# Denominator spread, scale sums, V weight loads and the seventh FFN1 item moved to other places in a fused transformer layer

### What does this kernel compute?

```python
# x: (2, 4096, 2048) f32; 16 query heads, 4 key/value heads of 128
q, k, v = LN(x) @ Wq, LN(x) @ Wk, LN(x) @ Wv          # rope on q and k
scores = 30 * tanh((q @ k.T + alibi) / sqrt(128) / 30)   # causal
x1 = x + softmax(scores) @ v @ Wo + bo
# FFN; each weight is made ternary in groups of 64 along its input axis
scale = clip(mean(abs(w_g)), 1e-8);  w_hat = clip(round(w_g / scale), -1, 1) * scale
gate, up = split(LN(x1) @ w_hat_gate_up.T)              # 2 x 8192
out = x1 + rms_norm(silu(gate) * up) @ w_hat_proj.T
```

### What does the change do?

V weights are loaded once tile 4 has landed (before: tile 3), with one semaphore for each quarter, and TensorE waits for each quarter as it comes to it. While the K/V loop fills (t below 0), ACT and DVE copy the transposed tile t+4 ahead of their other work on later tiles. The 64 sums of FFN2 weights run at the even blocks 12 to 138 instead of 0 to 126. A group's reciprocals are spread at m = n+3, behind `pe_pv` of block n+1, instead of at m = n+4 ahead of that of block n+2. In Wo, seven FFN1 items are quantised instead of six: the first ScalarE pass comes ahead of the loop, and each later step one iteration sooner.

```diff
@@ -379,10 +379,10 @@
         for i in range(4):
             g.dma_start(out=sb["wkb"][:, i * 2048:(i + 1) * 2048],
                         in_=ap["wk"][:, i * 2048:(i + 1) * 2048]).then_inc(s[f"wk_ld{i}"], 16)
-        g.wait_ge(s["xt_ld1"], 32)
+        g.wait_ge(s["xt_ld0"], 48)
         for i in range(4):
             g.dma_start(out=sb["wvb"][:, i * 2048:(i + 1) * 2048],
-                        in_=ap["wv"][:, i * 2048:(i + 1) * 2048]).then_inc(s["wv_ld"], 16)
+                        in_=ap["wv"][:, i * 2048:(i + 1) * 2048]).then_inc(s[f"wv_ld{i}"], 16)
 
     def lnfm_tile(self, t):
 
@@ -392,6 +392,8 @@
     def kv_act(self, a):
         s, sb, NT = self.s, self.sb, self.NT
         for t in range(-6, NT + 1 + self.VLAG):
+            if t < 0:
+                self.act_copies(a, t + 4)
             if 0 <= t + 5 < NT:
                 u = t + 5
                 b = 4 * (u % 2)
@@ -413,12 +415,8 @@
                     a.wait_ge(s["kro_t1"], t - 1)
                 a.activation(out=sb[f"kraw{t % 2}"][:], in_=self.k_bank[t % 2],
                              func=AF.Copy).then_inc(s["kro_raw"], 1)
-            if 0 <= t + 4 < NT:
-                u = t + 4
-                src = self.tp[0][:].rearrange("p (k n) -> p k n", n=128)
-                a.wait_ge(s["tp0"], u + 1)
-                a.copy(out=self.q_in_tile(u)[:, 0:8, :], in_=src[:, :, 0:32]).then_inc(s["qi_ev"], 1)
-                a.copy(out=self.lnfm_tile(u)[:, 0:8, :], in_=src).then_inc(s["tpe0"], 1)
+            if t >= 0:
+                self.act_copies(a, t + 4)
             if 0 <= t + 6 < NT:
                 u = t + 6
                 b = 4 * (u % 2)
@@ -428,6 +426,16 @@
                 a.wait_ge(s["ln_ln"], u + 1)
                 a.activation(out=sb["lsc"][:, b + 2:b + 3], in_=sb["lsc"][:, b + 1:b + 2], func=AF.Exp,
                              scale=-0.5).then_inc(s["ln_rs"], 1)
+
+    def act_copies(self, a, u):
+
+        s, sb = self.s, self.sb
+        if not 0 <= u < self.NT:
+            return
+        src = self.tp[0][:].rearrange("p (k n) -> p k n", n=128)
+        a.wait_ge(s["tp0"], u + 1)
+        a.copy(out=self.q_in_tile(u)[:, 0:8, :], in_=src[:, :, 0:32]).then_inc(s["qi_ev"], 1)
+        a.copy(out=self.lnfm_tile(u)[:, 0:8, :], in_=src).then_inc(s["tpe0"], 1)
 
     def q_in_tile(self, t):
 
@@ -466,11 +474,11 @@
                     tr.then_inc(s[f"tp{j}"], 1)
             if t >= self.VLAG:
                 n = t - self.VLAG
-                if n == 0:
-                    pe.wait_ge(s["wv_ld"], 64)
                 if n >= 2:
                     pe.wait_ge(s["v_ev"], n - 1)
                 for dc in range(16):
+                    if n == 0 and dc % 4 == 0:
+                        pe.wait_ge(s[f"wv_ld{dc // 4}"], 16)
                     mm = pe.matmul(self.v_bank[n % 2], self.lnfm_tile(n)[:, dc, :], sb["wvb"][:, dc * 512:(dc + 1) * 512],
                                    start=(dc == 0), stop=(dc == 15))
                 mm.then_inc(s["v_mm"], 1)
@@ -494,6 +502,8 @@
                 self.dve_rope(v, "kro_", n, sb[f"kraw{n % 2}"][:], self.r_bank[n % 2],
                               sb[f"csb{ch % 2}"][:], sb[f"ssb{ch % 2}"][:], sb["rt1"][:], sb["rt2"][:],
                               sb["kfm"][:, at:at + 512])
+            if t < 0:
+                self.dve_copies(v, t + 4)
             if 0 <= t + 6 < NT:
                 u = t + 6
                 b = 4 * (u % 2)
@@ -508,18 +518,24 @@
                 v.wait_ge(s["ln_mv"], u + 1)
                 v.tensor_scalar(sb["lsc"][:, b + 1:b + 2], sb["lsc"][:, b + 1:b + 2], LN_EPS, None,
                                 ALU.add).then_inc(s["ln_ve"], 1)
-            if 0 <= t + 4 < NT:
-                u = t + 4
-                src = self.tp[1][:].rearrange("p (k n) -> p k n", n=128)
-                v.wait_ge(s["tp1"], u + 1)
-                v.tensor_copy(out=self.q_in_tile(u)[:, 8:16, :], in_=src[:, :, 0:32]).then_inc(s["qi_ev"], 1)
-                v.tensor_copy(out=self.lnfm_tile(u)[:, 8:16, :], in_=src).then_inc(s["tpe1"], 1)
+            if t >= 0:
+                self.dve_copies(v, t + 4)
             if 0 <= t + 6 < NT:
                 u = t + 6
                 b = 4 * (u % 2)
                 v.wait_ge(s["ln_rs"], u + 1)
                 v.scalar_tensor_tensor(sb["lsc"][:, b + 3:b + 4], sb["lsc"][:, b:b + 1], -1.0,
                                        sb["lsc"][:, b + 2:b + 3], ALU.mult, ALU.mult).then_inc(s["ln_nb"], 1)
+
+    def dve_copies(self, v, u):
+
+        s, sb = self.s, self.sb
+        if not 0 <= u < self.NT:
+            return
+        src = self.tp[1][:].rearrange("p (k n) -> p k n", n=128)
+        v.wait_ge(s["tp1"], u + 1)
+        v.tensor_copy(out=self.q_in_tile(u)[:, 8:16, :], in_=src[:, :, 0:32]).then_inc(s["qi_ev"], 1)
+        v.tensor_copy(out=self.lnfm_tile(u)[:, 8:16, :], in_=src).then_inc(s["tpe1"], 1)
 
     def dve_rope(self, v, R, n, raw, rot, cos, sin, t1, t2, out):
 
@@ -633,6 +649,9 @@
 
     NBLK = 144
 
+
+    SUMS = list(range(12, 140, 2))
+
     def after_q(self, eng):
         eng.wait_ge(self.s["qro_out"], 32)
 
@@ -684,9 +703,9 @@
                 pe.wait_ge(s["tanh"], m + 1)
                 qk(*blocks[m + 1][:3])
             if m >= 2:
-                if m >= 4 and blocks[m - 4][4]:
-                    self.pe_spread(pe, blocks[m - 4][6])
                 self.pe_pv(pe, *blocks[m - 2])
+            if m >= 3 and m - 3 < self.NBLK - 1 and blocks[m - 3][4]:
+                self.pe_spread(pe, blocks[m - 3][6])
 
     def pe_pv(self, pe, k, g, b, first, last, n, hg):
         s, sb = self.s, self.sb
@@ -788,8 +807,8 @@
                 if hg:
                     v.wait_ge(s["rc_bc"], hg)
                 v.reciprocal(sb["rc_sb"][:], self.psS[:, 0:128]).then_inc(s["den_rc"], 1)
-                if n % 2 == 0 and n // 2 < self.n2:
-                    self.dve_scale_ahead(v, n // 2)
+                if n in self.SUMS:
+                    self.dve_scale_ahead(v, self.SUMS.index(n))
                 v.wait_ge(s["rc_bc"], hg + 1)
                 v.wait_ge(s["ctx_cp"], hg + 1)
                 out = (sb["ctxb"][:].rearrange("p (h n) -> p h n", n=1024)
@@ -797,8 +816,8 @@
                 v.tensor_tensor(out, sb["ctx_sb"][:].rearrange("p (h q) -> p h q", q=128),
                                 self.bc_bank.rearrange("p (h q) -> p h q", q=128),
                                 ALU.mult).then_inc(s["ctx"], 1)
-            if n % 2 == 0 and n // 2 < self.n2 and not last:
-                self.dve_scale_ahead(v, n // 2)
+            if n in self.SUMS and not last:
+                self.dve_scale_ahead(v, self.SUMS.index(n))
 
     def attn_pool(self, g):
 
@@ -916,10 +935,10 @@
             if kl:
                 self.pe_ln2_sums(pe, kl - 1, 0)
                 self.pe_ln2_sums(pe, kl - 1, 1)
-            if 2 <= kl < 16 and kl % 2 == 0:
-                self.pe_group_sum(pe, (kl - 2) // 2)
-            if 1 <= kl < 15 and kl % 2 == 1:
-                self.pe_group_parts(pe, (kl - 1) // 2)
+            if kl < 14 and kl % 2 == 1:
+                self.pe_group_sum(pe, kl // 2)
+            if kl < 14 and kl % 2 == 0:
+                self.pe_group_parts(pe, kl // 2)
         self.pe_ln2_sums(pe, DC - 1, 0)
         self.pe_ln2_sums(pe, DC - 1, 1)
 
@@ -973,11 +992,13 @@
             a.activation(out=sb["rstd"][:, cut], in_=sb["rstd"][:, cut], func=AF.Exp,
                          scale=-0.5).then_inc(s["ln2_rs"], 1)
 
+        a.wait_ge(s["pv"], self.NBLK)
+        self.act_abs_sign(a, 0)
         for kl in range(DC - 1):
             for_sums(kl, 0)
             for_sums(kl, 1)
-            if kl < 14 and kl % 2 == 0:
-                self.act_abs_sign(a, kl // 2)
+            if kl < 12 and kl % 2 == 1:
+                self.act_abs_sign(a, (kl + 1) // 2)
         a.activation(out=sb["one"][:], in_=sb["ones_sb"][:, 0:1], func=AF.Ln)
         for_sums(DC - 1, 0)
         mean_square(0)
@@ -998,10 +1019,10 @@
                                    ALU.add, ALU.add).then_inc(s["x1_add"], 1)
             if tc == 0:
                 continue
-            if 2 <= kl < 14 and kl % 2 == 0:
-                self.dve_ternary(v, (kl - 2) // 2)
-            if 1 <= kl < 15 and kl % 2 == 1:
-                self.dve_parts(v, (kl - 1) // 2)
+            if kl < 14 and kl % 2 == 1:
+                self.dve_ternary(v, kl // 2)
+            if kl < 14 and kl % 2 == 0:
+                self.dve_parts(v, kl // 2)
         self.dve_ln2_stats(v, 0)
         for kl in range(DC):
             self.dve_ln2(v, kl, 0, kl)
@@ -1381,7 +1402,6 @@
     def ffn_dve_early(self, v):
         self.dve_up(v, 1, 0)
         self.dve_up(v, 3, 0)
-        self.dve_ternary(v, 6)
         self.dve_parts(v, 7)
         for kl in range(16):
             self.dve_ln2(v, kl, 1, 16 + kl)
```

(2 more changed lines are left out.)

### What did one profiled run look like?

How to read it: one execution, slowest core, us unless ns; L and a number is a source line. 1 busy time by engine, 2 the same in 40 slices (tenths; PEclk the granted TensorE clock), 3 DMA queues, 4 the chain that set the end, 5 groups by cost and what they waited for, 6 DMA issues and landing times.

```text
span 2594.9 us, 40217 instructions; the slowest of 8 cores (2584.4 to 2594.9 us)
## 1 busy us (share of the span) xinstructions
PE 2370.0 (91%) x13956; PEld 1072.7 (41%) x13956; DVE 1679.7 (65%) x2248; ACT 1571.8 (61%) x1264; POOL 350.3 (14%) x428
## 2 busy tenths in 40 slices
PE   1999998778777778998999999999999999999999
PEld 1555443333322223433444444444444444444444
DVE  3777254577777652358777777777777776665664
ACT  3655212479999996443666666666666666564552
POOL 0000000000000000001322222222222221000000
PEclk9999998799999999999999999999999999999999
DMA  8444143333444333863244444444444447655640
GB/s 197 164 148 144 35 96 60 64 66 66 82 74 75 64 65 78 194 151 54 45 71 69 71 69 71 68 70 70 67 73 68 69 73 136 129 106 108 128 98 33
DMA packets 63269, 231.54 MB, mean 89 GB/s; under 512 B 7776, under 2 KB 8160, under 8 KB 58976
## 3 DMA queue, kind: packets, MB, share of 16 engines
q0 software_dynamic: 42624, 155.21, 36.6%
q1 hardware_dynamic: 20448, 73.76, 8.1%
HBM read 367.35 MB, written 16.78 MB: 148 GB/s over the span
## 4 chain that ended last, share of the span: by engine, by line
PE 72%; ACT 10%; issue 9%; DVE 5%; DMA 3%; POOL 0%; DVEq 0%; ACTq 0%; POOLq 0%; SPq 0%
PE pq L1239 24%; PE pq L1300 17%; ACT p4b L768 7%; PE pf4t L1239 6%; PE pq L587 4%; PE pq L451 4%; PE pq L936 4%; PE pf5t L474 2%; PE pf4t L474 2%; PE pf7t L1130 2%; ACT u L757 2%; DMA xt<-x_all 1%; PE pq L649 1%; DVE part L825 1%; PE psS L1149 1%
## 5 line engine op out<-in xcount | busy, mean ns | idle before, releaser
L1239 PE MATMUL pq<-ln2x,slots 128*128 128x512 bf16 x1968 | 523.0, 381 | 11.6 <-DVE ln2x L1041 11.5
L1239 PE MATMUL pq<-ln2x,slotsb 128*128 128x512 bf16 x1280 | 338.6, 379 | 0.1
L1300 PE MATMUL pq<-hn,slots 128*128 128x512 bf16 x1472 | 319.7, 379 | 0.0
L1115 ACT ACTIVATE ab<-slots 128x2048 bf16<-128x2048 bf16 x122 | 232.4, 1905 | 134.2 <-DVE slots L1199 80.5
L757 ACT ACTIVATE u<-pq 128x2048 f32<-128x2048 f32 (+1 forms) x144 | 250.0, 1736 | 74.2 <-PE pq L654 48.5
L1196 DVE TENSOR_TENSOR ab<-ab,sc 128x2048 bf16<-128x2048 bf16 x192 | 277.4, 1445 | 20.0
L1239 PEld LDWEIGHTS pq<-ln2x,slots 128*128 128x128 bf16 x1968 | 189.1, 98 | 230.0 <-issue 26.5
L1359 ACT ACTIVATE sqb<-hn 128x512 bf16<-128x512 bf16 x128 | 80.7, 631 | 317.1 <-DVE hn L1379 223.4
L1194 DVE TENSOR_TENSOR ab<-ab,th 128x2048 bf16<-128x2048 bf16 x192 | 239.3, 1246 | 25.6 <-DVE th L1172 25.3
L768 ACT ACTIVATE p4b<-u 128x2048 bf16<-128x2048 f32 (+1 forms) x144 | 253.3, 1760 | 0.0
L1117 ACT ACTIVATE slots<-slots 128x2048 bf16<-128x2048 bf16 x122 | 233.2, 1912 | 11.7 <-ACT ab L1115 0.7
(11 more groups left out here) (140 smaller groups left out, 3103.9 us busy)
## 6 DMA issues: line engine op xcount, KB each, us to landing
slots<-w POOLq DMA_DIRECT2D x122, 512.0 KB, 5.2
slotsb<-w POOLq DMA_DIRECT2D x70, 512.0 KB, 5.2
xt<-x_all SPq DMA_DIRECT2D x32, 1024.0 KB, 5.1
aw<-w POOLq DMA_DIRECT2D x64, 512.0 KB, 6.2
wqh<-wq POOLq DMA_DIRECT2D x16, 512.0 KB, 5.1
xt_own<-xt_own SPq DMA_DIRECT2D x16, 512.0 KB, 8.6
x1s<-x SPq DMA_DIRECT2D x16, 512.0 KB, 7.8
x1l<-x1s SPq DMA_DIRECT2D x16, 512.0 KB, 7.0
```

The source lines that it names most:

```text
L1115: a.activation(out=ab, in_=w, func=AF.Abs).then_inc(s["q_abs"], 1)
L1239: mm = pe.matmul(self.f1_out(m, tc), self.slot(m)[:, dc * 128:(dc + 1) * 128], self.half("ln2x", dc, tc), start=(dc == 0), stop=(dc == 15))
L1300: mm = pe.matmul(self.f2_bank[2 * (d % 2) + tc], w[:, k * 128:(k + 1) * 128], hn[:, hc * OWN + tc * 512:hc * OWN + tc * 512 + 512], start= ...
```

### What were the times without the change?

| What | Value |
| --- | --- |
| median of 3 runs | 2597.12 us (2594.41 to 2641.78) |
| profiled execution, its own time | 2596.79 us |
| its span on the slowest core (core 7) | 2594.9 us |
| spans of all cores | 2584.4 to 2594.9 us |
| PE, DVE, ACT busy | 91%, 65%, 61% of the span |
| mean granted TensorE clock of the cores | 0.982 to 0.987 of full speed |
| granted clock 430 to 600 us, core 7 | 0.83 |
| PE, DVE, ACT busy 0 to 50 us | 5.59, 15.24, 14.69 us |
| PE, DVE, ACT busy 430 to 600 us | 126.17, 106.75, 104.14 us |
| PE, DVE, ACT busy 800 to 900 us | 76.17, 69.51, 95.83 us |
| PE, DVE, ACT busy 1150 to 1200 us | 38.45, 43.53, 14.56 us |

### What happened to the run time?

The kernel now needs 1.2% less time.

| | before | changed |
| --- | --- | --- |
| median of 5 runs | 2597.12 us | 2565.55 us |
| profiled execution, its own time | 2596.79 us | 2563.78 us |
| span, median of the 8 cores | 2591.2 us | 2559.2 us |
| mean granted TensorE clock of the cores | 0.982 to 0.987 | 0.988 to 0.992 |

The medians differ by 31.6 us; the ratio of the two kernels is 0.988, 95% interval 0.9863 to 0.9897. In one of the five executions of each kernel a die of the chip ran slower; these two (2641.78 and 2721.08 us) count in the medians above, but such executions are left out of every ratio and every profile here.

The account below looks back on a forecast made before the run. The prediction took a VectorE and TensorE round to bound attention's first twelve blocks, and ScalarE the later groups. Terms 9 + 14 + 4 + 3 - 5 = 25 us of 2597 gave 2572 us, range 2552 to 2590.

Parts of the forecast that it names:

- K/V start: Start of the K products: copies first and V weights held one more tile let K start near 41 us; 9 us gained.
- sums out of the first twelve blocks: Attention's first twelve blocks: six sums and one addition, 23 us of VectorE, move to blocks 128 to 138; 14 us gained.
- earlier spread in the short groups: Attention's short groups: spreading reciprocals one block sooner frees the copies; about 4 us gained.
- one item less before FFN1: Between the layer norm's halves: quantising item 6, near 4 us on VectorE, leaves the chain; TensorE limits the gain to 3 us.
- spread in the long groups: Later attention groups, bound by ScalarE: the 0.91 us spread precedes the next scores; 0.2 us in some 24 groups, 5 us lost.
- share of 60%: Attention's first twelve blocks: about 60% of the 23 us of removed VectorE work lies on the path, giving 14 us.
- a clock that dips less: Attention's short groups: some of the about 4 us from spreading one block sooner comes through the clock; no separate size.
- strongest way to a slower kernel: Early spread: TensorE waits for the reciprocal behind the mask, 24 groups lose 1.5 us each, 36 against 24 gained; 2609 us.
- discount for the bytes still to come: K start: all the same bytes must still arrive before steady work, so 9 us was taken, not 20.

### Why was the prediction right, and which terms were off?

The forecast was 2572 us from gains of 9 (K/V start), 14 (sums out of the first twelve blocks), 4 (earlier spread in the short groups) and 3 (one item less before FFN1), less 5 (spread in the long groups). Measured were 2565.55 us against 2597.12, 31.6 us less, 6.6 more than forecast. Every part went the forecast way; the K/V start was put too high by 3 us and the short groups too low by 9.

**Main cause of the measured outcome: the six sums of FFN2 weights no longer stand in VectorE's queue while attention works through its short groups.** With the sums moved and the spread left where it was, attention fell from 563.2 to 538.9 us, by 24.3, which is no less than the 22.9 us by which it fell in the full change. With the sums put back and everything else as changed, the kernel took 2579.95 us and attention 16.4 us more. Six stand-in reductions of the same form, on data already in SBUF, brought back 11.9 of these 16.4 us; the rest (the first sum's wait for its load, one addition, the weights' traffic) is not told apart.

**Short groups: mechanism right, size wrong (18 forecast, 27.1 measured).** The forecast took the 23 us of VectorE's time (six reductions of 3.67 us and one addition of 1.04), put 60% of it on the path, 14 us, and added 4 us for the earlier spread. Slots 1 to 3 fell from 167.3 to 140.2 us. How the 27.1 us divide depends on which part goes first. Sums first: 23.3 us for them and 3.7 for the spread, so the share of 60% was the mis-sized step and nearly all of the 23 us lay on the path. Spread first (sums left at 0 to 126): about 11 us for it and 16 for the sums, so the spread was. That the forecast's 4 us meets 3.7 is therefore no proof of its reasoning. Both remove delays from the same round, and their gains do not add: over all of attention the early spread alone is worth 6.5 us, and with the sums moved nothing.

What both terms left small is that a delay in a short group is passed on. VectorE's late copy of the denominators makes TensorE wait (23.0 us in the median of the cores before, 8.6 with the sums alone moved, 1.2 with both), the next scores come late, and the granted TensorE clock in slot 1 was 0.74 before, 0.91 after, 0.84 with the sums alone moved and 0.84 with the stand-in reductions (medians of the cores). At the lower clock four score products took 1.82 us instead of 1.02. Slot 2 too, whose own sums stayed, fell from 52.8 to 41.4 us with the sums moved and the spread in its old place. The forecast named a clock that dips less, but only for the spread. That the clock carries part of the extra is read from these rows, not isolated by a run. The granted clock in the traces is at each moment either full or half (TensorE's levels of 2.4 and 1.2 GHz); a mean of 0.74 is a mixture of them.

**Later groups: 5 lost forecast, 5.7 measured** (slots 4 to 7: 379.7 us with the spread back in its old place, 385.4 with it early). The reason was the forecast's: ScalarE bounds these groups, and one tanh in each (slot 7, all cores) waits 0.42 us instead of 0.09 for scores that now come behind the 0.91 us spread. The forecast spread its 5 us over 24 groups at 0.2 us; the mean over the 16 groups of these slots is 0.35. Its strongest way to a slower kernel, 2609 us, was that TensorE waits in the early spread and each of 24 groups loses 1.5 us: right in where the loss arises and about four times too large. The gains of 24 us that it sets against this loss are not its own terms, which come to 26 without the spread's 4. Over all of attention the earlier spread, with the sums moved, is no gain: 540.3 us with it, 538.9 without.

**K/V start: 9 forecast, 6.0 measured.** The first K product did start at 44.8 us instead of 61.0, near the forecast's 41. The statistics of tile 5 came 11.6 us sooner, more than the 8 forecast. But the V weights now run beside tile 6, whose statistics start at 58.7 instead of 60.9 us, and from its third K product to the fifth TensorE has no pause (0.1 us idle), the third at a reduced clock (5.7 us instead of 3.61). The forecast's discount for the bytes still to come was the right step and too small; it had no term for that clock, about 2 us by these rows, which no run isolates. It also credited copies first with a share; with the copies in their old order and V held back the fifth K product came at 80.4 us, with copies first and V at its old place at 85.9, with both at 81.3, before at 87.2. Holding V back is the cause.

**Before FFN1: 3 forecast, 3.5 measured.** One quantisation less stands between the two halves of the layer norm. As forecast, TensorE's own work is what remains there: 3.45 us for the product of the sixth FFN1 item.

### What carries over to other kernels?

Work that fills an engine's spare time is free only where that engine is not in the round that sets the pace; look at short groups and at fill phases apart from the long steady part, as six of 64 reductions here cost 16 to 24 us (by whether the other change is in) and the same six at the end nothing. Delays that meet in one round do not add, so undo each part alone before crediting it: here neither the early spread nor the early copies showed a gain beside the part that worked. A load held back does not vanish; ask which load it meets next.

### What did the runs show of the hardware?

- The reduction of 2048 bf16 values per partition along a stride of 128 elements took 3.67 us, that of 512 f32 values 1.04 us: about 1.8 and 2.0 ns for each value. "VectorE: DVE Perf Modes" of the Trainium skill (The perf-mode tier table) gives this operation only the 1x mode. The same page (Specifications) names 0.96 GHz as the engine's clock; one value a cycle would be, as an estimate from that page without an instruction's fixed cost, 2.13 and 0.53 us. The measured times are 1.7 and 2.0 times as long.
- Removing 23.1 us of VectorE's work from a round, and nothing else from attention, gave back 23.4 to 24.3 us (by the two ways of taking the median), with the granted TensorE clock of slot 1 going from 0.74 to 0.84. That all of the removed work comes back as time was not expected.
- While the changed kernel's K/V loop filled, TensorE waited 5.4 to 7.3 us for a late tile (by core), and the granted clock was at half for 7 to 10 us, from within this wait into the third K product, which took 5.7 us where the ones behind it took 3.61.
- A 1 MB tile load took 4.90 us with no weight load in flight, 11.21 us beside the four K weight loads and 12.86 us beside the four of V (core 4 of the changed kernel).
